# Two layers with a delta rule: set places for the side streams, keys' squares in one instruction, a level's products in two banks

### What is the reference?

```python
q = _causal_dw_conv_silu(x @ Wq, conv_q).reshape(bsz, seq_len, H, KD)
k = _causal_dw_conv_silu(x @ Wk, conv_k).reshape(bsz, seq_len, H, KD)
v = _causal_dw_conv_silu(x @ Wv, conv_v).reshape(bsz, seq_len, H, VD)
q = _l2norm(q)
k = _l2norm(k)
...
def step(state, inp):
    q_t, k_t, v_t, a_t, b_t = inp
    retained = jnp.einsum('bhvk,bhk->bhv', state, k_t)
    ...
    state = a4 * (state - b4 * rk) + b4 * vk
    o_t = jnp.einsum('bhvk,bhk->bhv', state, q_t)
    return (state, o_t)
```

### Which lines change?

The interleaving by rates gives way to three tables that say how many steps each stream draws at each of the 30 steps of an `invert`. The keys' squares of a chunk become one ScalarE instruction, whose rows VectorE adds up, and the scaled keys (`kdec`) are made by ScalarE instead of VectorE. The queries are no longer transposed for their norm: GpSimd squares them and TensorE adds them up with a column of ones. Heads 2 and 3 of a level's first products go to another bank, and VectorE copies them while ScalarE copies heads 0 and 1. A projection item comes every third step of `project` instead of every second.

```diff
-    STEPS, ITEM, GATE, VALUE, TURN = 50, 2, 22, 26, 30
+    STEPS, ITEM, GATE, VALUE, TURN = 52, 2, 30, 34, 38
+    PROJECTION = {3: 1, 5: 2} | {k: 3 for k in range(7, 30, 4)} | {k: 1 for k in range(9, 30, 4)}
+    WALKS = ({3: 1, 5: 1} | {k: 1 for k in (6, 9, 10, 13, 14, 17, 18, 21, 22, 25)}, {3: 1, 5: 1, 29: 3} | {k: 1 for k in (6, 9, 10, 13, 14, 17, 18, 21, 22, 25, 26, 27, 28)})
+    ROUTES = {3: 1, 5: 1, 29: 2} | {k: 1 for k in (6, 9, 10, 13, 14, 17, 18, 21, 22, 25, 26)}
...
 project_tensor
-                    ins = e.transpose(bk[7 - k][:, h * P:(h + 1) * P], kq[:, h, k, t * P:(t + 1) * P], g.ident[:])
+                    ins = e.transpose(bk[7][:, h * P:(h + 1) * P], kq[:, h, 0, t * P:(t + 1) * P], g.ident[:])
+            h = self.at(u, self.TURN + 2, H)
+            if h is not None:
...
+                e.wait_ge(self.q_squared, 4 * n + h + 1)
+                for t in range(TPB):
+                    ins = e.matmul(bk[6][:, t * H + h:t * H + h + 1], self.square[:, 1].rearrange("p h n -> p (h n)")[:, t * P:(t + 1) * P], g.ones[:, 0:1], start=True, stop=True)
+                ins.then_inc(self.q_summed, 1)
...
 project_scalar
                 for h in range(H):
-                    ins = e.activation(self.square[:, k, h, :], bk[7 - k][:, h * P:(h + 1) * P], ACT.Square, accum_out=self.sums[:, k, H * t + h:H * t + h + 1])
+                e.activation(self.square[:, 0], bk[7][:].rearrange("p (h n) -> p h n", h=H), ACT.Square).then_inc(self.k_squared, 1)
...
+                for h in range(H):
+                    ins = e.activation(self.kdec[par][:, t, h, :], bk[7][:, h * P:(h + 1) * P], ACT.Copy, scale=self.kd[par][:, 5, t, h:h + 1])
...
 project_vector
-                e.tensor_tensor(self.kdec[par][:, t], bk[7][:].rearrange("p (h n) -> p h n", h=H), self.kd[par][:, 5, t, :, None].broadcast_to((P, H, P)), ALU.mult).then_inc(self.kdec_made, 1)
+                e.tensor_reduce(self.sums[:, H * t:H * t + H], self.square[:, 0], AX.X, ALU.add).then_inc(self.k_summed, 1)
...
 project_gpsimd
+                e.tensor_tensor(self.square[:, 1].rearrange("p h n -> p (h n)"), q, q, ALU.mult).then_inc(self.q_squared, 1)
...
 invert_tensor
-                        ins = e.matmul(bk[0][32 * h:32 * h + 32, c * P:(c + 1) * P], Mc[:, c * H + h, :], X[:, c, h, :], start=True, stop=True)
+                        ins = e.matmul(bk[0 if h < 2 else 3][32 * h:32 * h + 32, c * P:(c + 1) * P], Mc[:, c * H + h, :], X[:, c, h, :], start=True, stop=True)
...
             e.wait_ge(self.B_made, 7 * m + l)
+            e.wait_ge(self.B_made2, 5 * m + l)
...
 invert_scalar
-            for h in range(H):
...
+            for h in range(2):
+                ins = e.activation(*self.spread(h, l), ACT.Copy)
...
 invert_vector, in the second of a level's four steps
+            e.wait_ge(self.T_made, 6 * m + l)
...
+            for h in (2, 3):
+                ins = e.tensor_copy(*self.spread(h, l))
+            ins.then_inc(self.B_made2, 1)
...
 walk
-            main, here = invert(e, n, 0), state(e, n, 0)
-            side_by_side((next(main) for _ in range(6)), (last, 0.5), (ahead, 0.67))
-            side_by_side(main, (last, 0.64), (ahead, 0.8), (beside, 0.62))
...
+            for pair in range(2):
+                for k, _ in enumerate(invert(e, n, pair)):
+                    for steps, places in ((last, self.WALKS[1 - pair]), (ahead, self.PROJECTION), (beside, self.ROUTES)):
+                        for _ in range(places.get(k, 0)):
+                            next(steps, None)
+                finish(last)
+                last = state(e, n, pair)
+            finish(ahead)
```

More of the change, by code:

```diff
@@ L449, in __init__ @@
         self.vT = sb("d_vT", [P, 2, SEQ])
-        self.square, self.sums = sb("d_square", [P, 2, H, P]), sb("d_sums", [P, 2, TPB * H])
+        self.square, self.sums = sb("d_square", [P, 2, H, P]), sb("d_sums", [P, TPB * H])
         self.norm, self.inv2, self.eq = sb("d_norm", [P, TPB * H]), sb("d_inv2", [P, TPB * H]), two("eq", [P, TPB * H])
@@ L477, in __init__ @@
         self.k_squared, self.q_squared, self.v_scaled, self.gate_weighted = (sem(n) for n in ("k_squared", "q_squared", "v_scaled", "gate_weighted"))
+        self.k_summed, self.q_summed = (sem(n) for n in ("k_summed", "q_summed"))
         self.G, self.E_made, self.KQ, self.M_made, self.D_made = (sem(n) for n in ("G", "E_made", "KQ", "M_made", "D_made"))
         self.M_split, self.M_split2, self.eye_set, self.Xc_made, self.X_split, self.X_split2 = (sem(n) for n in ("M_split", "M_split2", "eye_set", "Xc_made", "X_split", "X_split2"))
-        self.X_turned, self.T_made, self.Z_made, self.B_made, self.P_half, self.P_made, self.zeroed = (sem(n) for n in ("X_turned", "T_made", "Z_made", "B_made", "P_half", "P_made", "zeroed"))
+        self.X_turned, self.T_made, self.Z_made, self.B_made, self.B_made2, self.P_half, self.P_made, self.zeroed = (sem(n) for n in ("X_turned", "T_made", "Z_made", "B_made", "B_made2", "P_half", "P_made", "zeroed"))
         self.S_zero, self.QS, self.Uh, self.O1, self.stepped = (sem(n) for n in ("S_zero", "QS", "Uh", "O1", "stepped"))
@@ L502, in project_sync, with at @@
             yield
-    def at(self, u, first, count):
-        j = (u - first) // 2
-        return j if (u - first) % 2 == 0 and 0 <= j < count else None
+    def at(self, u, first, count, apart=2):
+        j = (u - first) // apart
+        return j if (u - first) % apart == 0 and 0 <= j < count else None
     def project_tensor(self, e, n):
@@ L512, in project_tensor @@
         for u in range(self.STEPS):
-            j, q, r, t = self.at(u, self.ITEM, 10), self.at(u, self.GATE, 2), self.at(u, self.VALUE, 2), self.at(u, self.TURN, 2 * TPB)
+            j, q, r, t = self.at(u, self.ITEM, 10, 3), self.at(u, self.GATE, 2), self.at(u, self.VALUE, 2), self.at(u, self.TURN, TPB)
             if j is not None:
@@ L520, in project_tensor @@
                 elif n:
-                    e.wait_ge((self.q_squared, self.kdec_made)[j], 4 * n)
+                    e.wait_ge((self.scaled, self.kdec_made)[j], 4 * n)
                 for c in range(KC):
@@ L544, in project_tensor @@
             if t is not None:
-                t, k = t // 2, t % 2
                 e.wait_ge(self.silu, 10 * n + 10)
                 if t == 0:
-                    e.wait_ge(self.v_made, 2 * n + 1 + k)
+                    e.wait_ge(self.v_made, 2 * n + 1)
                 else:
-                    e.wait_ge((self.kdec_made, self.q_squared)[k], 4 * n + t)
+                    e.wait_ge(self.kdec_made, 4 * n + t)
                 for h in range(H):
-                    ins = e.transpose(bk[7 - k][:, h * P:(h + 1) * P], kq[:, h, k, t * P:(t + 1) * P], g.ident[:])
-                ins.then_inc((self.k_turned, self.q_turned)[k], 1)
+                    ins = e.transpose(bk[7][:, h * P:(h + 1) * P], kq[:, h, 0, t * P:(t + 1) * P], g.ident[:])
+                ins.then_inc(self.k_turned, 1)
+            h = self.at(u, self.TURN + 2, H)
+            if h is not None:
+                if h == 0:
+                    e.wait_ge(self.v_made, 2 * n + 2)
+                e.wait_ge(self.q_squared, 4 * n + h + 1)
+                for t in range(TPB):
+                    ins = e.matmul(bk[6][:, t * H + h:t * H + h + 1], self.square[:, 1].rearrange("p h n -> p (h n)")[:, t * P:(t + 1) * P], g.ones[:, 0:1], start=True, stop=True)
+                ins.then_inc(self.q_summed, 1)
             yield
@@ L558, in project_scalar @@
         for u in range(self.STEPS):
-            j, i, q, r, t = self.at(u, self.ITEM + 1, 10), self.at(u, self.ITEM + 5, 9), self.at(u, self.GATE + 1, 2), self.at(u, self.VALUE + 1, 2), self.at(u, self.TURN + 1, 2 * TPB)
+            j, i, q, r, t = self.at(u, self.ITEM + 1, 10, 3), self.at(u, self.ITEM + 6, 9, 3), self.at(u, self.GATE + 1, 2), self.at(u, self.VALUE + 1, 2), self.at(u, self.TURN + 1, TPB)
             if j is not None:
@@ L584, in project_scalar @@
             if t is not None:
[L585 to L590, removed]
+                e.wait_ge(self.k_turned, 4 * n + t + 1)
                 if 4 * n + t:
-                    e.wait_ge(squared, 4 * n + t)
+                    e.wait_ge(self.k_summed, 4 * n + t)
+                e.activation(self.square[:, 0], bk[7][:].rearrange("p (h n) -> p h n", h=H), ACT.Square).then_inc(self.k_squared, 1)
+                if t == 0:
+                    e.wait_ge(self.kd_in[par], 16 * (n // 2 + 1))
                 for h in range(H):
-                    ins = e.activation(self.square[:, k, h, :], bk[7 - k][:, h * P:(h + 1) * P], ACT.Square, accum_out=self.sums[:, k, H * t + h:H * t + h + 1])
-                ins.then_inc(squared, 1)
-            if u == self.TURN + 18:
+                    ins = e.activation(self.kdec[par][:, t, h, :], bk[7][:, h * P:(h + 1) * P], ACT.Copy, scale=self.kd[par][:, 5, t, h:h + 1])
+                ins.then_inc(self.kdec_made, 1)
+            if u == self.TURN + 11:
                 if n:
@@ L599, in project_scalar @@
```

(40 more changed lines are left out.)

### Where does the old version spend its time?

The page is one execution under the profiler, slowest core; times in us unless marked ns, Lnnn a source line. Parts: engine busy times, 40 slices in busy tenths (PEclk is TensorE's granted clock), DMA queues, the critical chain, the costliest instruction groups (busy, mean ns, idle before and its releaser), DMA issues. The chain is left out here.

```text
span 4390.3 us, 62549 instructions
## 1 busy us (share of the span) xinstructions
PE 3374.5 (77%) x23189; PEld 2354.3 (54%) x23196; DVE 2217.7 (51%) x4914; ACT 1719.3 (39%) x4163; POOL 733.4 (17%) x724
## 2 busy tenths in 40 slices
PE   3588887788887688887467778307558999999998
PEld 3356655566655466666356656306444555555544
DVE  5455666466667356666134434704334444544444
ACT  1465665465566456664122222002113333333331
POOL 0000012400001510001402320052310110111110
PEclk6799997798988689996579889758778899999999
DMA  4200001300000400000377753256640000000000
GB/s 141 79 15 16 21 6 56 128 16 15 16 11 25 152 22 21 16 6 25 119 229 263 254 181 106 78 182 217 234 173 17 20 25 10 25 20 20 20 15 15
DMA packets 230106, 330.71 MB, mean 75 GB/s; under 512 B 34352, under 2 KB 154800, under 8 KB 229424
## 3 DMA queue, kind: packets, MB, share of 16 engines
q1 hardware_dynamic: 188080, 234.29, 16.6%
q0 software_dynamic: 22528, 67.26, 4.2%
q10 hardware_dynamic: 19200, 25.17, 1.6%
HBM read 224.68 MB, written 101.97 MB: 74 GB/s over the span
## 5 line engine op out<-in xcount | busy, mean ns | idle before, releaser
L523 PE MATMUL banks<-s_d_xT,s_w_qkvg 128*128 128x512 f32 x640 | 359.2, 690 | 25.1 <-DMA s_d_xT<-xnT 18.2
L2320 ACT ACTIVATE s_g_pT<-banks 128x1536 f32<-128x1536 f32 (+1 forms) x96 | 153.0, 1594 | 451.8 <-PE banks L2208 451.8
L616 DVE SCALAR_TENSOR_TENSOR s_d_kq<-banks,s_conv_w,s_d_kq 128x511 f32<-128x511 f32 (+2 forms) x384 | 286.3, 747 | 47.6 <-ACT s_d_kq L568 37.2
L2284 DVE TENSOR_REDUCE s_g_nmax<-banks 128x4 f32<-128x512 f32 (+3 forms) x128 | 188.0, 1490 | 192.4 <-PE banks L2192 192.2
L839 ACT ACTIVATE s_d_X<-s_d_Xc 32x256 f32<-32x256 f32 x320 | 131.9, 412 | 276.8 <-DVE s_d_Xc L870 202.3
L2633 PE MATMUL banks<-s_m_we,s_m_tT 128*128 128x512 f32 x512 | 233.9, 602 | 3.5 <-DVE s_m_x L2696 3.2
L1561 PE MATMUL banks<-s_q_xsT,s_q_w 128*128 x1008 | 175.1, 302 | 63.7 <-DMA s_q_w<-w12p 47.4
L1561 PEld LDWEIGHTS banks<-s_q_xsT,s_q_w 128*128 128x128 f32 x1008 | 167.7, 214 | 95.8 <-issue 80.2
L1471 PE MATMUL banks<-c_ident,s_q_xs 128*128 128x128 f32 x256 | 47.1, 330 | 208.3 <-DMA s_q_xs<-xs 199.9
L1587 ACT ACTIVATE s_q_hT<-banks,s_q_w 128x128 f32<-128x128 f32 x252 | 91.2, 367 | 296.0 <-PE banks L1561 231.4
L523 PEld LDWEIGHTS banks<-s_d_xT,s_w_qkvg 128*128 128x128 f32 x640 | 126.4, 217 | 143.3 <-issue 127.3
(11 more groups left out here) (367 smaller groups left out, 7873.3 us busy)
## 6 DMA issues: line engine op xcount, KB each, us to landing
s_q_w<-w12p SPq DMA_DIRECT2D x252, 257.0 KB
s_q_xs<-xs SPq DMA_DIRECT2D x32, 516.0 KB
s_q_acc<-xs SPq DMA_DIRECT2D x32, 512.0 KB
s_r_xT<-xfT SPq DMA_DIRECT2D x12, 1024.0 KB
s_r_work<-xf SPq DMA_DIRECT2D x24, 512.0 KB
og<-s_d_o SPq DMA_DIRECT2D x16, 512.0 KB, 3.0
s_b_og<-og SPq DMA_DIRECT2D x8, 1024.0 KB, 9.4
s_x_in<-x SPq DMA_DIRECT2D x8, 512.0 KB, 4.7
```

The source lines that it names most:

```text
L523: ins = e.matmul(bk[6 + j % 2][:], w[:, par, c, self.COL[what] + h * P:self.COL[what] + (h + 1) * P], xT[:, c, :], start=(c == 0), stop=(c ...
L616: e.scalar_tensor_tensor(d[:, a:], bk[6 + j % 2][:, 0:SEQ - a], cw[:, par, k0 + 3 - a:k0 + 4 - a], d[:, a:], ALU.mult, ALU.add).then_inc(s ...
L2284: e.tensor_reduce(self.nmax[:, t, :].rearrange("p (k d) -> p k d", k=4)[:, :, 16], psum[:, 0:4, a:a + (t + 1) * P], AX.X, ALU.max, negate= ...
L2320: e.activation(self.pT[c][:], psum[:, 0:4, 0:self.COLUMNS[c]], ACT.Exp).then_inc(self.exped, 1)
```

### How fast was the old version?

| what | us |
|---|---|
| median of 3 runs (lowest to highest) | 4403.59 (4398.71 to 4410.04) |
| the profiled execution's own time; its span | 4392.25; 4390.3 |
| busy in the span: TensorE, VectorE, ScalarE, GpSimd | 3374.5, 2217.7, 1719.3, 733.4 |
| first and last copy of a level's products (L809), start in the span | 205.5 and 2098.1 |
| busy in 1600 to 1800 us: TensorE, VectorE, ScalarE, GpSimd | 170.96, 125.34, 126.35, 19.02 |
| TensorE's waits in 1640 to 1880 us, all lines summed | 36.3 |

### What did the forecast say?

TensorE was taken as nearest its limit, with only its waits left to win: 8.1 us a pair, about 258 us over 32 pairs. Taking 40%, about 104 us, gave 4300 us, between 4195 and 4395.

### Faster or slower?

New time over old: 1.0356, so slower.

The changed kernel takes 4556.97 us (median of 10 runs, 4530.27 to 4587.39) where the kernel before takes 4401.94 us (10 runs, 4384.05 to 4410.63): the ratio is 1.0356, with a 95% interval of 1.0327 to 1.0386. It is slower by some 155 us. The profiled execution took 4561.4 us, its span is 4559.5 us.

The account below looks back on a forecast made before the run.

Parts of the forecast that it names:

- TensorE's work hardly changes: Queries' norm on TensorE: sixteen transposes become sixteen one-column products with a weight load each, with hardly any change in work.
- the set places would shrink the waits by 40%: Pair loop: a projection item behind each level's first products shrinks some waits; 40% of 258 us taken, about 104 us.
- the stretch that the forecast was read from: 240 us of the kernel before: 18 level masks, 4.5 pairs, TensorE waits of 36.3 us, 8.1 a pair.
- two copies on VectorE shorten the chain: Level chain: two of four product copies move to VectorE, up to 0.74 us less in four levels, worth some 35 us.
- The strongest way to the other side: Half of 160 level copies wait behind VectorE's 2.2 us tap blocks: 179 us more, near 4479 us; slower had chance 0.12.
- the forecast 15: ScalarE's relief a call: 8 us from the squares and scaled copies plus 7 us from the level's products.
- The squares gave up 2.8 us and not 8: Keys' and queries' squares on ScalarE: 15 us a call replaced by about 7 us, so 8 us a call given up.

### Why was the prediction wrong?

The main cause of the measured outcome is TensorE's granted clock in the second pair of each call. The loop over the pairs grew by 224.9 us; 193.9 of them are busy time of TensorE on 2% more instructions, 30.9 its waits. The clock of the second pairs fell from 0.86 to 0.70, and these pairs went from 55.1 to 73.6 us, while the first pairs got 3.3 us shorter. The fall lies from a pair's third level on, where the one-column sums stand: 26.2 us at 0.90 became 39.3 us at 0.60. Length times clock of the loop stayed at about 1610 us, so the loss of 225 us in the loop is, within that reckoning, all clock. Two parts of the change bring it about, and each was altered on its own. With the projection's steps in the second pair drawn two at a place instead of three and one, the kernel took 4423.9 us instead of 4557.0. With the queries' sums made 128 columns wide instead of one, it took 4488.9 us. With both it took 4322.4 us, 1.5% less than the kernel before, at a clock of 0.92 in the second pairs.

- That TensorE's work hardly changes when sixteen transposes become sixteen one-column products. This is the step that failed first. Instructions stay alike, but the sum took TensorE's busy time as fixed and had no term for the clock, and that busy time went from 1508.4 to 1702.4 us in the loop. From the third level of the second pairs on, 39.3 us at a clock of 0.60 became 35.7 us at 0.79 with the wider products alone, 34.7 us at 0.68 with the steps apart alone, and 29.4 us at 0.93 with both. The wider products raised the clock although TensorE's waits did not shrink (422.9 us in the loop against 389.1), so what they won was not a wait. With the old interleaving and all else of the change kept, that part still ran at 0.61. How the one-column products lower the clock, no run shows. The Trainium skill, page "TensorE: Matmul & The Clock Gate", section "What's actually happening", says that the array's clock stands at one of two levels, 1.2 or 2.4 GHz. The trace agrees: stretches in which the clock did not change read 0.50 (21 us of a second pair of the changed kernel) and 1.00 (31.7 us of a second pair with both edits).
- That the set places would shrink the waits by 40%, worth 104 us. Over the loop TensorE's waits grew instead, from 358.2 to 389.1 us. In the stretch that the forecast was read from they are 35.4 us in 240, against 36.3, but it holds fewer pairs: 9.4 us a pair against 8.1. That stretch was also a mild one; the loop before has 11.6 us a pair. The tables took away the wait for the product copies and put in others, because three steps at one place set two halves of the gate, and two transposes of keys, back to back: the second waits some 2 us for ScalarE. With the steps apart the waits fell to 350.2 us, and the second pairs up to their third level took 29.3 us at a clock of 0.92 instead of 34.3 us at 0.82; before the change they took 28.9 us, also at 0.82, so in that part the time was not lost to a lower clock than before.
- That two copies on VectorE shorten the chain by up to 0.74 us in four levels. The direction was right under the tables, where the wait for a copy fell from 71.1 to 15.4 us in the loop, but a 32x256 copy out of the bank took 426 ns on VectorE, not the 310 ns of a copy from SBUF that stood for it. The split alone, put into the kernel before, made it slower by 68 us (4469.1 us); undoing it in the changed kernel gained 36 us, or 26 by the ratios to the kernel before. Why it costs there, with so short a wait, stays open; the loop's clock was 0.79 instead of 0.77.
- The strongest way to the other side, a level's copy stuck behind VectorE's blocks of convolution taps (4479 us), named the wrong mechanism: the changed kernel waits only 15.4 us for that copy. With the rest of the change under the old interleaving (4596.6 us) such waits come to 136.4 us, but all waits together to 367.5 us, 9 more than before the change: there too the loop's time is lost in busy time, 184.4 us more of it, at a clock of 0.78.
- ScalarE was relieved, by 1080.5 - 898.2 = 182.3 us in the loop's 15.5 calls, or 11.8 us a call against the forecast 15. The products gave up 7.1 us a call, as forecast. The squares gave up 2.8 us and not 8: the forecast added the rows of a square and of its accumulator read, 273 and 204 ns, but the two overlap, and 488 squares occupied ScalarE for 147.5 us in the loop, 0.30 us each. Loads of ScalarE's tables, 104 in place of 136 at 1.28 us, gave up another 2.6 us that the forecast did not have, and small rises elsewhere took some back. No gain in time followed that the runs could show apart from the clock.
- What the prediction missed on the good side: the new places finish the routes inside the loop, so the part behind it is 62.3 us shorter. With the old interleaving it was back at its old length (2332.7 us against 2330.2). Without this the change would have lost more, and it is most of what the kernel with both edits is ahead by.

How much of the clock's fall is due to the waits that the steps brought, and how much to the order of the work around them, was not separated: the edit that draws them apart changes both.

### What carries over to other kernels?

Where TensorE is near its limit, look at the granted clock stage by stage before and after, beside TensorE's busy time on the same instructions and its waits. Here busy time grew by 193.9 us and waits by 30.9, and length times clock stayed: the time was lost to the clock. The product alone does not tell why a clock fell; it also stayed (1619 us against 1606) where only the two banks were put in and the waits grew as well. Making products thinner while their weight loads stay saved little here (at full clock eight one-column products took 0.95 us, eight of 128 columns 1.06 us), and it lost 68 us. When several steps of a stream are drawn at one place, check whether the second needs an answer of another engine to the first. When two rows of a profile belong to one instruction, check whether they overlap before adding them.

### What did the runs show of the hardware?

- TensorE's clock stayed at half through a stretch in which it was busy for most of the time: 18.53 of 21.00 us, at a granted clock of 0.50, in a second pair of the changed kernel.

```profile
1921.00:1942.00 21.00, 18.53 (x150) 15.75 (x150) 12.59 (x29) 8.29 (x26) 3.12 (x3) 0.50 0.00 1
```

- More work made the kernel faster: 127 more columns in each of 16 products a call gained 68 us alone, and 102 us where the steps were apart (4423.9 to 4322.4 us; by the ratios to the kernel before, 89 us).
- A 32x256 copy out of a bank of products took 426 ns on VectorE and 371 ns on ScalarE (means over the loop of the changed kernel, this shape alone); between tiles of SBUF the two took 319 and 412 ns in the loop of the kernel before.

```profile
L894 DVE COPY s_d_TB<-banks 32x256 f32<-32x256 f32 x248 | 105.7, 426 | 43.7 <-remote 24.8 <-PE banks L768 14.2
L829 ACT ACTIVATE s_d_TB<-banks 32x256 f32<-32x256 f32 x248 | 92.0, 371 | 51.4 <-PE banks L768 27.2 <-remote 22.7
```

- ScalarE's square with a sum along the row shows as two rows, ACTIVATE of 273 ns and an accumulator read of 204 ns, that overlap: over the loop of the kernel before, the 488 of each occupied ScalarE for 147.5 us and not 228.
